# A decoder layer on eight cores: the first units' loads, one small early read, and the order of the high and low halves

## The chip, the cores and the metric

The kernel runs on the 8 NeuronCores of one Trainium2 chip. Each core computes one of 8 batch elements with a program of its own; no data goes between the cores, and each reads all weights from HBM. The time is in device microseconds and is that of the slowest core. Several executions of a kernel agree within about 0.3%.

## The reference

Each batch element has 128 rows (tokens) of 512 numbers. The layer has three parts, each followed by a residual sum and a LayerNorm:

```python
qkv = silu(x @ qkv_w.T)                      # 32 heads of 128, q, k and v
scores = (q @ k.T) * decay(head)             # linear attention, causal, in blocks of 32 rows
attn = scores @ v                            # (the blocks chained by a state with the same decay)
y = sigmoid(x @ gate_w.T) * norm_w * rms_normalised(attn)
x = layernorm(x + y @ out_w.T)
# cross-attention: 32 query heads, 8 key/value heads, rotary positions, mask, softmax
x = layernorm(x + softmax(mask(rope(x @ Wq) @ rope(ctx @ Wk).T / sqrt(128))) @ (ctx @ Wv) @ Wo)
# gated feed-forward, int32 weights with scales, 1376 hidden
x = layernorm(x + (silu(x @ w_gate.T) * (x @ w_up.T)) @ w_down.T)
```

All of it is fp32. Over the 128 rows of one batch element the chained blocks are the same as one causal product of 128 by 128 with a decay table for each head, and that is how the kernel computes it.

## The kernel before

**Units.** The weights are cut into units of 512 x 512 fp32 (1 MB; 128 partitions of 8 KB, four chunks `k` of 2 KB each). `_stream` gives their order: for each group `g` of four heads q, k, v, gate and, from group 1 on, the output product of the group before (`out`); then the cross-attention (`kx`, `vx`, `qx`, `outx`), then the feed-forward. Units 0 to 3 are q, k, v and gate of group 0. Unit 4, the fifth, is q of group 1; unit 5 is its k, 6 its v, 7 its gate; unit 8 is `out` of group 0, and unit 9, the tenth, is q of group 2.

**Loads.** SyncE issues one load per unit, in order, into a ring of 8 slots (L392); unit n waits until TensorE has used unit n - 8 (L387). `PIECES` cuts the first units' loads by chunks: unit 0 comes whole, units 1 to 4 in two pieces of 4 KB rows, each with a semaphore of its own. All loads go to the same 16 DMA engines, each of which moves eight of the 128 rows. ScalarE issues the load of x before everything else (L502), and some small ones after it.

**High and low halves.** Where a unit is not in `WHOLE`, it is split: ScalarE copies the weights to fp32r (`w_hi`, L444), VectorE subtracts (`w_lo`, L676), and TensorE does three fp32r products (hi x hi, lo x hi, hi x lo) for each chunk, six matmuls for a half unit. Both copy and subtract by half units of two chunks; half 2n is the first of unit n, half 2n + 1 the second, so halves 8 and 9 are unit 4, 16 and 17 unit 8, 18 and 19 unit 9. The units in `WHOLE` are multiplied in fp32 straight from the loaded data, each chunk by one matmul that the trace records as two. Units 0 to 3 are whole.

**What sets the order.** Each engine has a program written out in order. ScalarE and VectorE put the copies and subtractions between their other work by two tables, `HI_AHEAD` and `LO_AHEAD`: ahead of the named step, all halves below the given number that aren't yet done are done first, and each of them waits for its load. A later step of the engine can't overtake them. In the kernel before, `("probs", 0): 9` puts half 8's subtraction ahead of the decay product of group 0.

**The steps of a group**, by engine: TensorE projects q (L1056), turns `z` of the group before, projects k, turns q (L1149), projects v, turns k, projects gate, does the scores (L1171), the `out` unit of the group before, and the scores times v (`y_ps`, L1183). ScalarE empties the banks: the square of `y_ps` (`square`, L469), `q_sb` and `k_sb` with SiLU (L458), the high half of y (`z_hi`), `q_t` from the turned q (`copy_turned`, L463), `v_sb`, and `gate` (L548). VectorE does `z` (gate times `y_ps`, L697), y (L709), its low half (L719), `k_t` (L836), and the decay product `probs` (L850). The scores need `q_t` and `k_t`; `y_ps` needs `probs` and `v_sb`; the turn of `z` needs the square.

**The start.** TensorE runs `keep_clock` matmuls on zeros (L1189) until x and the first weights are there. ScalarE computes the 32 decay tables (L507). Around the end of the attention part (L558 to 566) ScalarE loads another table of functions. In the cross-attention the order is similar; there `outx` units multiply `yx_hi` and `yx_lo` (split) or `yx_full` (whole), made from `y_ps` by L582, L944 or L579, and `yx_lo` of head group 6 stands behind the last softmax's `normalise` on VectorE.

Of the kernel before, what the change touches and what calls it, by code (L numbers as in the profile page):

```python
# [26 lines left out]
P = 128  # L27
# [82 lines left out]
WHOLE = {UNIT[name] for name in (("q", 0), ("k", 0), ("out", 7), ("outx", 0), ("outx", 1), ("outx", 6), ("outx", 7), ("qx", 0), ("kx", 1), ("v", 0), ("gate", 0))}  # L110
SPLIT = [n for n in range(len(UNITS)) if n not in WHOLE]

COPIED = [n for n in range(len(UNITS)) if n not in WHOLE or n >= FFN_START]

PIECES = {n: [slice(0, 2), slice(2, 4)] for n in range(5)}
PIECES[0] = [slice(0, KC)]
# [15 lines left out]
def wholes_before(kind, g):  # L132
# [6 lines left out]
HI_AHEAD = {("gate", 0): 9, ("square", 0): 10, ("q", 1): 12, ("y_hi", 0): 14, ("turned_q", 1): 17, ("v", 1): 19,  # L139
            ("gate", 1): 20, ("square", 1): 21, ("q", 2): 23, ("y_hi", 1): 26, ("turned_q", 2): 27, ("v", 2): 28,  # L140
            ("square", 2): 32, ("y_hi", 2): 35, ("v", 3): 41, ("gate", 3): 42, ("q", 4): 43, ("y_hi", 3): 44,
            ("k", 4): 47, ("gate", 4): 50, ("square", 4): 53, ("q", 5): 54, ("k", 5): 55, ("turned_q", 5): 59,
            ("v", 5): 60, ("square", 5): 63, ("q", 6): 65, ("y_hi", 5): 66, ("turned_q", 6): 68, ("gate", 6): 72,
            ("square", 6): 74, ("q", 7): 75, ("y_hi", 6): 76, ("v", 7): 79, ("square", 7): 83, ("load_exp", 0): 84,
            ("y_hi", 7): 89, ("x_hi", 1): 90, ("x_full", 1): 92, ("turned_qx", 0): 95, ("turned_qx", 0): 95,
            ("exps", 0): 97, ("turned_probs", 0): 101, ("exps", 1): 102, ("turned_probs", 1): 106,
            ("exps", 2): 107, ("turned_kx", 1): 108, ("turned_probs", 3): 109, ("exps", 4): 113,
            ("turned_probs", 5): 116, ("exps", 6): 121, ("turned_probs", 6): 122, ("turned_probs", 7): 123,
            ("load_silu", 0): 125, ("x_hi", 2): 127, ("f_gate", 0): 128, ("f_gate", 1): 131, ("mid_hi", 0): 134,
            ("f_gate", 2): 137, ("mid_hi", 1): 138}  # L150

LO_AHEAD = {("probs", 0): 9, ("z", 0): 10, ("norm_w", 0): 11, ("y", 0): 12, ("y_lo", 0): 14, ("k_t", 1): 16,
            ("probs", 1): 19, ("z", 1): 21, ("y", 1): 23, ("y_lo", 1): 26, ("k_t", 2): 27, ("rows", 0): 28,
            ("z", 2): 30, ("y", 2): 32, ("y_lo", 2): 35, ("k_t", 3): 36, ("probs", 3): 39, ("z", 3): 41,
            ("y", 3): 42, ("y_lo", 3): 44, ("k_t", 4): 47, ("probs", 4): 49, ("z", 4): 51, ("y", 4): 52,
            ("y_lo", 4): 54, ("k_t", 5): 57, ("probs", 5): 59, ("z", 5): 62, ("y", 5): 64, ("k_t", 6): 68,
            ("probs", 6): 69, ("cap", 1): 72, ("y", 6): 73, ("y_lo", 6): 77, ("ctx_lo", 0): 79, ("z", 7): 83,
            ("y_lo", 7): 84, ("rotated_kx", 0): 85, ("residual", 0): 86, ("x_lo", 1): 91, ("qx", 1): 92,
            ("sined_qx", 1): 95, ("normalise", 0): 97, ("normalise", 1): 101, ("normalise", 2): 105,
# [22 lines left out]
def build(nc, x_t, x_rows, ctx_t, pos, mask, weights, ffn_weights, ffn_scales, norm_w, decay, rope_table, consts, out):  # L182
# [43 lines left out]
    sin_q = sb("sin_q", [P, 2, 64])  # L226
    cap = sb("cap", [P, SEQ])
    cst = sb("cst", [P, P + 4])
    nw = sb("nw", [P, HEADS])
    scales = sb("scales", [P, 3])  # L230
    pos_i = sb("pos_i", [P, 1], INT32)
    pos_f = sb("pos_f", [P, 1])
# [144 lines left out]
    with nc.Block() as block:  # L377
# [642 lines left out]
        def _(pe):  # L1020
# [169 lines left out]


            pe.wait_ge(zeros_set, 1)
            keep_clock(11, squares, width=DIM // 2)


            pe.wait_ge(x_in, 16)
# [257 lines left out]
```

## Time and profile before

| | |
|---|---|
| Runs shown | 270.13, 269.53, 269.3 us; median 269.53 |
| Profiled execution | 271.29 us; span of its slowest core (3) 269.5 us |
| Spans of all cores | 264.6 to 269.5 us |
| TensorE (PE) busy | 258.0 us, 96% |
| VectorE (DVE) busy | 214.5 us, 80% |
| ScalarE (ACT) busy | 186.6 us, 69% |
| Copies of high halves, L444 | 116, mean 1039 ns |
| Subtractions of low halves, L676 | 116, mean 1203 ns |
| Loaded from HBM | 72.44 MB, mean 270 GB/s |
| Chain that ended last | PE 75%, issue 11%, DMA 8%, DVE 3%, SP's queue 2% |

The page is of the slowest core of one execution; times in the trace count from the first instruction of that core. The chain of waits goes back from the last instruction, at each step to what released it. A timeline row gives start, duration, engine, line, operation, output and inputs, and in brackets how long the engine was idle before and what released it; rows of matmuls overlap, because they are pipelined. PEclk is the granted share of TensorE's full clock.

### The profile page before, as it was taken

The page shows a single profiled execution, that of the slowest core. Times are in us where ns is not written, and L with a number is a line of the kernel's source. Part 1 is how long each engine was busy: PE and PEld are TensorE (multiplying, and loading weights), DVE is VectorE, ACT ScalarE, POOL GpSimd, SP SyncE. Part 2 cuts the span into 40 slices and gives each one's busy share as a digit, 9 for nine tenths or more (in the row PEclk, how much of TensorE's full clock was granted, in tenths as well). Part 3 has the DMA queues.
Part 4 walks back from the last instruction along what each step waited for, and adds up shares of the span by engine and source line. Part 5 has one row for each costly group of instructions (what it writes and reads, how often), then busy time and mean ns, then how long its engine had stood idle before and what let it go on. Part 6 is the DMA issues. An engine that isn't in the chain of part 4 may idle for free.

```text
span 269.5 us, 3498 instructions; the slowest of 8 cores (264.6 to 269.5 us)
## 1 busy us (share of the span) xinstructions
PE 258.0 (96%) x1231; PEld 199.6 (74%) x1231; DVE 214.5 (80%) x288; ACT 186.6 (69%) x324; POOL 8.7 (3%) x16
## 2 busy tenths in 40 slices
PE   7998699999999999999999999989999999999992
PEld 6553588888888888888888766757776787578982
DVE  1100689897997979999789798999899995799784
ACT  8711678887796986988867647399578496664920
POOL 0000000001510000000000000000000000000000
PEclk9999799999999999999999999999999999999999
DMA  6999999999999999999999979958385677383001
GB/s 161 267 269 328 326 328 342 333 338 344 336 336 343 345 333 340 327 341 336 336 342 340 328 254 332 359 210 300 120 272 201 233 286 255 111 308 120 2 0 39
DMA packets 12001, 72.93 MB, mean 271 GB/s; under 512 B 1728, under 2 KB 2240, under 8 KB 4048
## 3 DMA queue, kind: packets, MB, share of 16 engines
q1 hardware_dynamic: 11376, 72.29, 80.1%
q10 hardware_dynamic: 576, 0.35, 0.6%
q8 instruction: 10, 0.16, 0.2%
q0 software_dynamic: 32, 0.07, 0.1%
q14 instruction: 7, 0.06, 0.1%
HBM read 72.44 MB, written 0.26 MB: 270 GB/s over the span
## 4 chain that ended last, share of the span: by engine, by line
PE 75%; issue 11%; DMA 8%; DVE 3%; SPq 2%; ACT 1%; POOLq 0%; POOL 0%; DVEq 0%
PE proj L1056 40%; PE acc L1056 16%; DMA raw<-weights 8%; PE turned_ps L1149 7%; PE y_ps L1183 3%; PE y_ps L1279 3%; PE scores_ps L1264 2%; PE scores_ps L1171 2%; SPq L392 2%; DVE w_lo L676 1%; PE scores_ps L1113 1%; ACT w_hi L444 0%; PE proj L1113 0%; PE y_ps L1113 0%; DVE pb L933 0%
## 5 line engine op out<-in xcount | busy, mean ns | idle before, releaser
L676 DVE TENSOR_TENSOR w_lo<-raw,w_hi 128x1024 fp32r<-128x1024 f32 (+2 forms) x116 | 135.2, 1203 | 11.3 <-ACT w_hi L444 11.0
L444 ACT ACTIVATE w_hi<-raw 128x1024 fp32r<-128x1024 f32 (+2 forms) x116 | 114.9, 1039 | 5.9 <-DMA raw<-weights 5.6
L1056 PE MATMUL proj<-w_hi,x_hi 128*128 128x512 f32 (+1 forms) x164 | 69.9, 427 | 0.0
L1056 PE MATMUL proj<-w_lo,x_hi 128*128 128x512 f32 (+1 forms) x164 | 64.2, 391 | 0.0
L1056 PE MATMUL proj<-w_hi,x_lo 128*128 128x512 f32 (+1 forms) x164 | 50.7, 390 | 0.0
L1056 PEld LDWEIGHTS proj<-w_hi,x_hi 128*128 128x128 f32 x164 | 31.3, 191 | 6.5 <-issue 1.6
L1056 PEld LDWEIGHTS proj<-w_hi,x_lo 128*128 128x128 f32 x164 | 30.9, 189 | 6.8
L1056 PEld LDWEIGHTS proj<-w_lo,x_hi 128*128 128x128 f32 x164 | 31.3, 191 | 6.3 <-issue 1.4
L1056 PE MATMUL proj<-raw,x_raw 128*128 128x512 f32 x40 | 18.2, 597 | 0.1
L591 ACT ACTIVATE pb<-pb,neg_max 128x128 f32<-128x128 f32 x32 | 12.5, 391 | 5.4 <-DVE neg_max L926 5.4
L1056 PEld LDWEIGHTS proj<-raw,x_raw 128*128 128x128 f32 x40 | 7.2, 189 | 8.2 <-issue 6.5
L1183 PE MATMUL y_ps<-v_sb,probs 128*128 128x128 f32 x64 | 8.9, 285 | 3.8 <-DVE probs L850 3.8
L1183 PEld LDWEIGHTS y_ps<-v_sb,probs 128*128 128x128 f32 x64 | 8.6, 197 | 5.1 <-DVE probs L850 4.6
L836 DVE COPY k_t<-turned_ps 128x512 f32<-128x512 f32 x8 | 5.5, 686 | 7.9 <-PE turned_ps L1149 7.9
L1056 PE MATMUL acc<-w_hi,y_hi 128*128 128x512 f32 x28 | 11.5, 412 | 0.0
L1056 PE MATMUL acc<-raw,yx_full 128*128 128x512 f32 x24 | 11.1, 592 | 0.0
L469 ACT ACTIVATE squares<-y_ps 128x512 f32<-128x512 f32 x8 | 4.8, 598 | 9.1 <-PE y_ps L1183 9.0
L1056 PE MATMUL acc<-w_lo,y_hi 128*128 128x512 f32 x28 | 10.9, 390 | 0.0
L458 ACT ACTIVATE q_sb<-proj 128x512 f32<-128x512 f32 x8 | 4.8, 598 | 8.8 <-PE proj L1056 8.8
L697 DVE SCALAR_TENSOR_TENSOR z<-gate,y_ps 128x512 f32<-128x512 f32 x8 | 5.5, 688 | 6.6 <-ACT squares L469 6.6
L1189 PE MATMUL y_ps<-squares 128*128 128x256 f32 x26 | 8.4, 492 | 1.4 <-DVE squares L786 1.4
L463 ACT ACTIVATE qx_t<-turned_ps 128x512 f32<-128x512 f32 x8 | 4.7, 591 | 6.9 <-PE turned_ps L1149 6.8
(168 smaller groups left out, 370.6 us busy)
## 6 DMA issues: line engine op xcount, KB each, us to landing
raw<-weights SPq DMA_DIRECT2D x56, 1024.0 KB, 14.5
raw<-ffn_weights SPq DMA_DIRECT2D x6, 1024.0 KB, 5.8
raw<-weights SPq DMA_DIRECT2D x8, 512.0 KB, 16.4
raw<-ffn_weights SPq DMA_DIRECT2D x2, 704.0 KB, 4.8
raw<-ffn_weights SPq DMA_DIRECT2D x1, 768.0 KB, 4.2
x_raw<-x_t ACTq DMA_DIRECT2D x1, 256.0 KB, 8.1
ctx_raw<-ctx_t SPq DMA_DIRECT2D x1, 256.0 KB, 13.8
x_res<-x_rows SPq DMA_DIRECT2D x1, 256.0 KB, 15.3
```

The lines of the kernel that those rows point to most:

```text
L392: sp.dma_start(dst, src).then_inc(piece_in[n][j] if n in PIECES else raw_in[n % RING], 16)
L444: nc.scalar.activation(dst, src, ACT.Copy).then_inc(hi_done, 1)
L591: last = nc.scalar.activation(pb[i % 2][:, h, :], pb[i % 2][:, h, :], ACT.Exp, bias=neg_max[i % 2][:, h:h + 1], accum_out=row_sum[i % 2][: ...
L676: nc.vector.tensor_tensor(slot_rows(w_lo, n, rows), src, slot_rows(w_hi, n, rows).bitcast(FP32), ALU.subtract).then_inc(lo_done, 1)
L697: nc.vector.scalar_tensor_tensor(out=z[:, :], in0=gate[:, :], scalar=1.0, in1=y_ps[:, :], op0=ALU.add, op1=ALU.mult).then_inc(gated, 1)
L836: nc.vector.tensor_copy(k_t[:, :, :], turned_bank(("k", g))[:, :, :]).then_inc(turned_free(("k", g)), 1)
L1056: ins = nc.tensor.matmul(bank, left, right, start=(first and m == 0), stop=(last and m == len(high + low) - 1))
L1149: last = nc.tensor.transpose(turned_bank(name)[0:source.shape[-1], c, :], source, ident)
L1171: last = nc.tensor.matmul(scores_ps[:, h, :], k_t[:, h, :], q_t[:, h, :], start=True, stop=True)
L1183: last = nc.tensor.matmul(y_ps[:, cols], probs[:, h, :], v_sb[:, cols], start=True, stop=True)
L1189: nc.tensor.matmul(bank[:, 0:width], tensor[:, 0:P], tensor[:, 0:width], start=True, stop=True)
L1279: nc.tensor.matmul(y_ps[:, :], vx[:, i, :], p_t[:, :, :], start=True, stop=True).then_inc(y_done, 1)
```

## The change

Five things. `PIECES`: units 0 and 1 are loaded in four pieces each, one chunk of 2 KB rows per load, instead of one and two loads. A small load is added on ScalarE's queue right behind that of x: the first 64 bytes (16 numbers) of each of the 128 rows of unit 4, into a tile that nothing reads; ScalarE waits for it at the end of the attention part. `LO_AHEAD` has no entry for the decay product of group 0 any more, so that no subtraction stands before it; both tables get new numbers throughout, and on ScalarE `v_sb` of group 0 now comes behind half 8. Unit `outx` 6 is no longer whole. The first `keep_clock` issues 10 matmuls instead of 11 (the trace records each as two).

```diff
-WHOLE = {UNIT[name] for name in (("q", 0), ("k", 0), ("out", 7), ("outx", 0), ("outx", 1), ("outx", 6), ("outx", 7), ("qx", 0), ("kx", 1), ("v", 0), ("gate", 0))}
+WHOLE = {UNIT[name] for name in (("q", 0), ("k", 0), ("out", 7), ("outx", 0), ("outx", 1), ("outx", 7), ("qx", 0), ("kx", 1), ("v", 0), ("gate", 0))}
 SPLIT = [n for n in range(len(UNITS)) if n not in WHOLE]
 
+FIRST_SPLIT = SPLIT[0]
 COPIED = [n for n in range(len(UNITS)) if n not in WHOLE or n >= FFN_START]
 
-PIECES = {n: [slice(0, 2), slice(2, 4)] for n in range(5)}
-PIECES[0] = [slice(0, KC)]
+PIECES = {0: [slice(k, k + 1) for k in range(KC)], 1: [slice(k, k + 1) for k in range(KC)],
+          2: [slice(0, 2), slice(2, 4)], 3: [slice(0, 2), slice(2, 4)], 4: [slice(0, 2), slice(2, 4)]}
...
-HI_AHEAD = {("gate", 0): 9, ("square", 0): 10, ("q", 1): 12, ("y_hi", 0): 14, ("turned_q", 1): 17, ("v", 1): 19,
-            ("gate", 1): 20, ("square", 1): 21, ("q", 2): 23, ("y_hi", 1): 26, ("turned_q", 2): 27, ("v", 2): 28,
...
+HI_AHEAD = {("v", 0): 9, ("gate", 0): 10, ("square", 0): 12, ("q", 1): 14, ("k", 1): 17, ("turned_q", 1): 20,
+            ("gate", 1): 21, ("square", 1): 23, ("q", 2): 25, ("y_hi", 1): 26, ("k", 2): 27, ("v", 2): 29,
...
-LO_AHEAD = {("probs", 0): 9, ("z", 0): 10, ("norm_w", 0): 11, ("y", 0): 12, ("y_lo", 0): 14, ("k_t", 1): 16,
-            ("probs", 1): 19, ("z", 1): 21, ("y", 1): 23, ("y_lo", 1): 26, ("k_t", 2): 27, ("rows", 0): 28,
...
+LO_AHEAD = {("z", 0): 10, ("norm_w", 0): 11, ("y", 0): 12, ("y_lo", 0): 14, ("k_t", 1): 16, ("probs", 1): 18,
+            ("z", 1): 21, ("y", 1): 22, ("y_lo", 1): 25, ("k_t", 2): 26, ("rows", 0): 28, ("z", 2): 30,
...
+    touched = sb("touched", [P, 16])
...
+    touch_in = sem("touch_in")
...
             act.dma_start(x_raw[:, :, :], x_t).then_inc(x_in, 16)
+            act.dma_start(touched[:, :], weights[FIRST_SPLIT, :, 0:16]).then_inc(touch_in, 16)
             act.preload_act_table(ACT.Exp)
...
             last_g = GROUPS - 1
             square(last_g)
+            act.wait_ge(touch_in, 16)
             ahead(("load_exp", 0))
...
             pe.wait_ge(zeros_set, 1)
-            keep_clock(11, squares, width=DIM // 2)
+            keep_clock(10, squares, width=DIM // 2)
```

The lines of the tables that are left out move single steps by one to five halves. Those that the text speaks of further: `("normalise", 7): 117` and `("yx_lo", 7): 123` in `LO_AHEAD`.

## Rows read from the trace of the kernel before

**Rows 1.** Span of each core, with the mean granted TensorE clock.
```profile
core 3: 269.5 us, clock 0.993
...
core 5: 266.2 us, clock 0.999
```

**Rows 2.** Chain that ended last, core 3: start us, us, what.
```profile
3.94 0.46 SPq L392
...
4.44 0.69 SPq L392
...
5.17 21.45 DMA raw<-weights
...
226.01 1.39 PE acc L1056 x6
...
230.36 1.72 PE acc L1056 x4
```

**Rows 3.** Timeline of core 3: start us, us, engine line op, [idle before <-releaser].
```profile
21.56 0.60 ACT L458 ACTIVATE v_sb<-proj 128x512 f32<-128x512 f32 x1 [4.40 <-PE proj L1056]
...
22.25 3.60 PE L1056 MATMUL proj<-raw,x_raw 128*128 128x512 f32 x8
...
26.64 1.06 ACT L444 ACTIVATE w_hi<-raw 128x1024 fp32r<-128x1024 f32 x1 [4.48 <-DMA raw<-weights]
...
29.61 1.58 PE L1183 MATMUL y_ps<-v_sb,probs 128*128 128x128 f32 x8 [3.76 <-DVE probs L850]
...
30.84 0.77 PE L1056 MATMUL proj<-w_hi,x_hi 128*128 128x512 f32 x1
...
33.81 0.39 PE L1056 MATMUL proj<-w_lo,x_hi 128*128 128x512 f32 x1
```

**Rows 4.** Windows, core 3, then 0: length, PE, PEld, DVE, ACT, POOL busy, PEclk, DMA, GB/s.
```profile
6.00:10.00 4.00, 3.94 (x16) 2.74 (x15) 0.00 (x0) 3.98 (x16) 0.00 (x0) 1.00 0.89 211
10.00:16.00 6.00, 6.00 (x17) 2.55 (x16) 0.69 (x1) 1.47 (x3) 0.00 (x0) 1.00 0.99 310
18.00:22.00 4.00, 3.94 (x17) 2.19 (x16) 0.69 (x1) 0.44 (x1) 0.00 (x0) 1.00 0.98 199
22.00:28.00 6.00, 3.85 (x12) 1.59 (x11) 0.27 (x1) 1.52 (x3) 0.00 (x0) 1.00 1.00 390
28.00:48.00 20.00, 18.39 (x88) 15.44 (x89) 17.57 (x19) 15.19 (x21) 0.00 (x0) 0.91 1.01 329
...
16.00:22.00 6.00, 6.00 (x26) 3.51 (x25) 0.69 (x1) 0.94 (x2) 0.00 (x0) 1.00 0.92 192
```

**Rows 5.** Loads issued at 3.94 and 4.44 us, core 3: KB each, us to landing.
```profile
raw<-weights SPq DMA_DIRECT2D x1, 512.0 KB, 16.8
...
raw<-weights SPq DMA_DIRECT2D x1, 512.0 KB, 18.5
```

**Rows 6.** Timeline of core 3, order of copies around the scores of group 1.
```profile
31.81 1.99 ACT L444 ACTIVATE w_hi<-raw 128x1024 fp32r<-128x1024 f32 x2
...
34.97 0.60 PE L1149 MATMUL turned_ps<-cst,z 128*128 128x128 f32 x4
...
41.76 0.58 ACT L463 ACTIVATE q_t<-turned_ps 128x512 f32<-128x512 f32 x1
...
44.03 1.06 ACT L444 ACTIVATE w_hi<-raw 128x1024 fp32r<-128x1024 f32 x1 [0.74 <-DMA raw<-weights]
...
44.56 0.83 PE L1171 MATMUL scores_ps<-q_t,k_t 128*128 128x128 f32 x6
```

**Rows 7.** Timeline of core 0, the same place.
```profile
39.93 1.05 PE L1171 MATMUL scores_ps<-q_t,k_t 128*128 128x128 f32 x8
40.05 1.06 ACT L444 ACTIVATE w_hi<-raw 128x1024 fp32r<-128x1024 f32 x1 [0.82 <-DMA raw<-weights]
```

**Rows 8.** Timeline of core 3, start of TensorE.
```profile
1.45 7.39 PE L1189 MATMUL y_ps<-squares 128*128 128x256 f32 x22 [1.45 <-DVE squares L786]
```

**Rows 9.** Windows, core 3, end of the attention part.
```profile
220.00:239.00 19.00, 18.95 (x88) 13.31 (x87) 14.06 (x22) 13.98 (x30) 0.00 (x0) 1.00 0.65 215
```

## What is predicted, and why

> **What bounds the kernel now.** I read the spans of the cores first, then the chain of waits, the windows, and the timeline around each place that the diff touches. The time is that of the slowest core. In the profiled execution that is core 3, with 269.5 us; the next slowest is core 5 with 266.2 [rows 1]. The execution itself took 271.29 us, so 1.8 us lie outside the span; the median shown is 269.53, and I carry the change worked out in the profile over to it.
>
> On core 3 the chain begins with weight loads: the load issued at 5.17 us, the first piece of the fifth unit (q of group 1, the first unit that is split into high and low halves), lands 21.45 us later, at 26.62 [rows 2]. ScalarE copies its high half (26.64, 1.06 us), VectorE subtracts the low half, and only then comes the decay product, so TensorE stands idle for 3.76 us before `y_ps` at 29.61 and starts q of group 1 at 30.84 [rows 3]. That first matmul takes 0.77 us, against 0.39 for one at 33.81, and over 28 to 48 us the granted clock is 0.91 [rows 3, 4]: after this idle time TensorE runs for a while at its lower level (1.2 instead of 2.4 GHz). From there to 238 us the chain is TensorE almost without a gap. So what shifts the first 45 us shifts the end, and what shortens a product later shortens the end.
>
> The weight stream has a slow stretch of its own: 199 GB/s from 18 to 22 us on core 3, then 390, then 329 in the long run; on core 0 it is 192 from 16 to 22 [rows 4]. It lies where the fourth unit ends and the fifth begins. Second piece of the fourth unit and first piece of the fifth: the piece before them lands at 3.94 + 16.8 = 20.7, they at 4.44 + 18.5 = 22.9 and 26.6 [rows 2, 5]. Two times 512 KB take 5.9 us; at 329 GB/s they would take 3.2.
>
> **The change part by part.**
>
> The decay product ahead of the low half. It can now run as soon as the scores are there. But `v_sb` goes behind the copy of half 8 on ScalarE (it was ready at 21.56 + 0.60), so `y_ps` still waits for the fifth unit: 26.64 + 1.06 + 0.60 + 0.05 = 28.35 instead of 29.61, 1.26 us earlier [rows 3]. The idle time before it falls from 3.8 to 2.5 us, and the low clock may go with it, worth about 1.2 us more on core 3. Whether this reaches the end depends on what is late next, below.
>
> The new order of copies. ScalarE now makes more copies before it empties a bank. Behind it in its queue:
> - `square` of group 0 waits for halves 10 and 11. With the landings of now, their copies run 31.81 to 33.8 [rows 6], then about 1.5 us for the square and `z`: 35.3, 0.3 later than `z` is turned now (34.97).
> - `k_sb` of group 1 goes behind half 16 (ninth unit).
> - `q_t` of group 1 goes behind halves 17, 18 and 19, so behind the tenth unit's landing; before it was behind half 16. That unit lands at 44.0 on core 3: the copy at 44.03 is released by the DMA, after 0.74 us idle. `q_t` is copied at 41.76 now, and the scores that need it run at 44.56 [rows 6]. In the new order: 44.0 + 2.0 (two copies) + 0.6 (`q_t`) + 0.05 = 46.65. TensorE would wait 2.1 us longer. Core 0: landing 40.05, scores at 39.93 [rows 7], so 2.8 later.
>
> Hence the scores of group 1 are the gate through which everything goes, and the gains of the first part are hidden behind it: without an earlier tenth unit the early part loses 2.1 us on core 3. Let D be the time by which the tenth unit lands earlier. The early part then changes by 2.1 - D, as long as TensorE isn't the bound itself: its products allow those scores no earlier than about 41.2 (the gate product ends at 22.25 + 3.60 = 25.85 [rows 3]; then 1 us for `y_ps`, 2.75 for q by two halves of 1.39 [rows 2], 2 for waiting on `z`, and from its turn to the scores 44.56 - 34.97 = 9.6 [rows 6]).
>
> D, from the read of 64 bytes of each row of the fifth unit. The trace has no such read. If the slow stretch belongs to the first access to these rows, and the read takes it away without paying for it elsewhere, the two pieces land at the steady pace: D = 5.9 - 3.2 = 2.7; at the pace of 390 GB/s that follows now [rows 4] they would take 2.7, and D is 3.2. By the mean rate, (329 - 199) x 4 / 329 = 1.6 us. If the same time is only spent earlier, or the stretch has another cause, D = 0; below that I see it only if both stretches are paid, by 1 us or so. I take 2.7: it is what the landings show, and it is the slowest DMA engine that sets a landing, not the mean rate.
>
> The Trainium skill (HBM Reference, Specifications) says that the two cores of a pair share their HBM, about 358 GB/s each with both streaming. By it the mended stretch would run at no more than that, and D would be (358 - 199) x 4 / 358 = 1.8 us. The steady 329 agrees; the 390 right after the slow stretch [rows 4] does not.
>
> Units 0 and 1 in four pieces each. Eight loads of 256 KB instead of one of 1 MB and two of 512 KB; SP issues five more, at 0.46 to 0.69 us each [rows 2], some 2.7 us, and all later loads of the first eight units move back by that. They land 15 to 20 us after issue, so this is covered while that backlog stands; without it, it would cost 2.7. TensorE can start on a quarter of unit 0, and x may land earlier, its packets standing beside shorter rows. But the clock-keeping matmuls fill TensorE until 8.84 (1.45 + 7.39) [rows 8], and one fewer of 11 saves 0.3 to 0.7 us. This gain also ends at the wait for the fifth unit. To the end: 0.
>
> The Trainium skill (DMA: Bandwidth & Descriptors, Rules for kernel authors) wants at least 1 MiB per DMA for full bandwidth. By it the pieces would slow the stream. Here 512 KB pieces do 310 GB/s from 10 to 16 us, hardly less than the 1 MB loads later [rows 4].
>
> The read's issue on ScalarE's queue, taken at the 0.46 us of a load's issue on SP [rows 2], delays the table load and the 32 decay tables by one issue; the decay product needs only the first four, 20 us later. Its semaphore wait stands at the end of the attention part: 0.
>
> Unit outx 6 split instead of whole. TensorE: half of a whole unit takes 1.72, half of a split one 1.39 [rows 2]; two halves, -0.67 us, and here TensorE is the bound. By the page's means it adds two copies (2 x 1.04 us, ScalarE), two subtractions (2 x 1.20) and one `yx_lo` (about 0.7) on VectorE. That is busy 14.06 of 19 us from 220 to 239 [rows 9], so it fits; its cost if it doesn't is up to 1 us, since the last `yx_lo` stands behind the last softmax. I take -0.7. The other moves in the orders of both engines while TensorE has no gap: 0, with +-0.5.
>
> **Sum.** 2.1 - 2.7 - 0.7 = -1.3 us on core 3: its 269.5 becomes 268.2, the profiled time 271.29 becomes 270.0, and the median 269.53 becomes 268.2. The other cores, with 266.2 at most and about 2.8 - 2.7 - 0.7 by core 0's rows, stay below.
>
> **Rivals.**
> - Slower: D near 0. ScalarE waits for the tenth unit with `q_t` behind it: 2.1 - 0.7 = +1.4, so 270.9. It decides below D = 1.4, and gives over 0.3% slower below D = 0.6. For it: nothing in the trace ties the slow stretch to a first access; it begins at 16 us on core 0, where the fourth unit is still landing, and there is a second one (211 GB/s from 6 to 10 us on core 3 [rows 4]) at another unit, which the read doesn't touch. The read may pay there what it saves later. Against: on core 3 the stretch falls squarely on the first loads of these rows [rows 5].
> - No change: half of the stretch goes, D about 1.4: 269.5. The mean-rate figure (1.6) points here: the stream catches up at 390 GB/s after the stretch anyway, and a stretch that is gone takes the catching up with it.
> - Faster still: the short rows calm the first slow stretch too, D near 5. Then TensorE bounds on core 3: 41.2 instead of 44.56 and the 0.7 are -4.1. But the other cores gain only 5 - 2.8 + 0.7 = 2.9 and less, so core 5 ends near 264, and the time is 264 + 1.8, some 266.
>
> **How the numbers follow.** Forecast 0.42, slower 0.30, no change 0.20, faster still 0.08. A measurement of this kernel tells about 0.3% (0.8 us) from no change: faster is below 268.7 and slower above 270.3. That gives faster 0.50, same 0.20, slower 0.30. The forecast's own range is 267.2 to 269.0; for 8 in 10 I take in the slower case up to D a little below 0 and most of the fastest: 266.2 to 271.2.
>
> **What would show it.** Each step in the trace of the changed kernel: the fifth unit's first piece landing before 24.5 us on core 3 and no rate near 200 GB/s from 16 to 22 us (D); the tenth unit landing near 41; a gap on TensorE before the scores of group 1, released by the copy of `q_t`; the decay product right behind the scores of group 0, but `y_ps` released by `v_sb`; outx 6 as two times six matmuls without a gap. The forecast is wrong if the slow stretch stays, or if ScalarE doesn't wait for the tenth unit ahead of `q_t`.

## The result

The changed kernel takes 281.36 us (median of 5 runs) where the kernel before takes 270.13 in the same comparison: a ratio of 1.045, with a 95% interval of 1.042 to 1.049. Forecast were 268.2 us and a range that ends at 271.2. The change costs some 4.5%. The profiled execution of the changed kernel took 281.36 us; its slowest core is core 2. In some executions, whatever the kernel, cores of a die run at a granted clock of 0.9 or less and the time is 288 us or more; these are left out of the ratios and of the times below, and where the traced execution is one of them (four_moved, late_fix) only its cores at 0.988 or more are read. Spans and mean granted clocks, as in [rows 1]:

```profile
core 1: 273.8 us, clock 0.999
core 2: 279.6 us, clock 0.981
```

Even the fastest core, whose clock is granted in full, is 4.3 us slower than the slowest core before. I cut both executions at five matmul starts, the same in every kernel, and take differences. The starts are from the timelines: scores of group 1 (self-attention), the turn of `z` of group 7, the turn of the first softmax `pb`, the scores of the fifth cross group, and the scores of the last.

| us | to scores(1) | to `z`(7) turned | to first `pb` turned | to cross scores 5 | to last scores | to the end | span |
|---|---|---|---|---|---|---|---|
| before, core 3 | 44.56 | 107.36 | 26.17 | 21.17 | 25.26 | 44.98 | 269.5 |
| before, core 0 | 39.93 | 107.56 | 26.19 | 21.17 | 25.28 | 44.97 | 265.1 |
| after, core 2 | 44.90 | 109.32 | 28.09 | 24.88 | 26.97 | 45.44 | 279.6 |
| after, core 1 | 41.28 | 109.30 | 28.06 | 24.42 | 25.28 | 45.46 | 273.8 |

From the second column on, the two cores of the kernel before agree within 0.2 us, so a difference there is the program's, or that of the granted clock behind it. Core 2 of after against core 3 of before: +0.34, +1.96, +1.92, +3.71, +1.71, +0.46, together +10.1. Nearly all of it comes after the first 45 us, and the first 45 us are where I had looked.

The chain of waits of the changed kernel, core 2 (start us, us, what):

```profile
16.53 25.81 DMA raw<-weights
42.36 2.01 ACT w_hi L449 x2
44.37 0.49 ACT q_t L468
44.90 1.16 PE scores_ps L1178 x8
...
108.13 1.04 ACT w_hi L449
109.17 0.48 ACT k_sb L463
...
149.08 3.79 ACT w_hi L449 x4
152.87 0.58 ACT squares L474 x2
153.47 0.70 DVE z L704
...
178.28 0.77 ACT pb L598 x4
179.04 1.89 ACT w_hi L449 x2
180.93 0.39 ACT pb L598 x2
...
181.56 0.70 DVE pb L940
...
204.29 0.48 ACT yx_hi L589
204.77 1.89 ACT w_hi L449 x2
206.66 0.49 ACT qx_t L468
207.19 1.77 PE scores_ps L1271 x8
...
238.35 0.95 ACT w_hi L449
239.29 0.49 ACT yx_hi L589
239.81 0.70 DVE yx_lo L951
240.55 1.66 PE acc L1063 x6
```

Six times the chain leaves TensorE for the same pattern: ScalarE copies high halves (`w_hi`, 1 to 4 of them, 0.95 us each), then does a step of 0.2 to 0.6 us for which TensorE waits. The first of these is the wait of `q_t` that I forecast. The second, at 109 us, is `("k", 5): 60`; between 93 and 108 us the chain runs over VectorE and ScalarE, but TensorE is idle only 0.25 us there. The other four are entries of the new `HI_AHEAD`: `("square", 7): 86`, `("exp3", 0): 101`, `("turned_qx", 4): 110`, `("yx_hi", 6): 123`. In the kernel before, the chain from 31 to 238 us was TensorE nearly throughout.

What the gaps measure on TensorE, in the timeline of after, core 2 (idle us before the instruction, and what ended it):

```profile
44.90 1.16 PE L1178 MATMUL scores_ps<-q_t,k_t 128*128 128x128 f32 x8 [0.19 <-ACT q_t L468]
...
154.22 0.66 PE L1156 MATMUL turned_ps<-cst,z 128*128 128x128 f32 x4 [1.48 <-DVE z L704]
...
182.31 0.66 PE L1156 MATMUL turned_ps<-cst,pb 128*128 128x128 f32 x4 [2.66 <-DVE pb L940]
...
207.19 1.77 PE L1271 MATMUL scores_ps<-kx_t,qx_t 128*128 128x128 f32 x8 [1.95 <-ACT qx_t L468]
...
240.55 0.50 PE L1063 MATMUL acc<-w_hi,yx_hi 128*128 128x512 f32 x1 [0.56 <-DVE yx_lo L951]
```

and the only row with such a gap on core 3 of the kernel before, from 145 to 230 us:

```profile
178.09 0.66 PE L1149 MATMUL turned_ps<-cst,pb 128*128 128x128 f32 x4 [0.76 <-DVE pb L933]
```

So a gap of 0.76 grows by 1.90 us, and gaps of 1.48, 1.95 and 0.56 are new. That is 5.9 us of the 10.1. All eight cores of the changed kernel have these four gaps within 0.02 us. Most of the rest is TensorE's granted clock behind the two gaps in the middle (windows of after, core 2; then core 1; columns as in [rows 4]):

```profile
184.00:188.00 4.00, 4.00 (x8) 1.77 (x8) 3.97 (x7) 2.37 (x10) 0.00 (x0) 0.62 0.33 76
...
207.00:211.00 4.00, 3.81 (x14) 3.10 (x15) 2.48 (x5) 3.54 (x6) 0.00 (x0) 0.57 0.57 238
```

```profile
205.00:209.00 4.00, 4.00 (x11) 1.82 (x10) 3.97 (x6) 3.83 (x12) 0.00 (x0) 1.00 0.33 131
```

On core 2 the granted clock falls to its lower level (1.2 GHz) for part of these 4 us; on core 1, with the same 1.95 us gap, it stays at 1.00. The stretch that follows the second gap takes 26.97 us on core 2 and 25.28 on core 1, so that fall costs 1.7 us; three of the eight cores have it. The first fall shows in the stretch between the two gaps: 24.88 us on core 2, where 21.17 of before and the gap of 1.95 make 23.12, so 1.8 us. Seven cores have that one. Against core 1, which keeps its clock, they lose only 0.5 us by it, because core 1 runs into another gap of 1.08 us at 186 us (below, at four_moved).

### The profile page after: what moved, and what is told of

Same layout as the page of the kernel before. It is cut to its first block, busy times and chain, and to the rows that moved or that the text cites. A ratio compares the mean times of both kernels' runs of the same rounds, so it can differ in the third digit from the quotient of the medians.

```text
span 279.6 us, 3514 instructions; the slowest of 8 cores (273.8 to 279.6 us)
## 1 busy us (share of the span) xinstructions
PE 261.8 (94%) x1233; PEld 201.3 (72%) x1233; DVE 216.9 (78%) x291; ACT 189.6 (68%) x326; POOL 9.6 (3%) x16
## 4 chain that ended last, share of the span: by engine, by line
PE 57%; DMA 13%; issue 11%; ACT 10%; DVE 7%; SPq 1%; POOLq 0%; POOL 0%; DVEq 0%
PE proj L1063 30%; PE acc L1063 13%; DMA raw<-weights 13%; ACT w_hi L449 6%; PE turned_ps L1156 5%; DVE w_lo L683 3%; PE scores_ps L1271 3%; PE y_ps L1286 2%; PE scores_ps L1178 2%; PE y_ps L1190 2%; ACT pb L598 2%; SPq L397 1%; DVE neg_max L933 1%; PE scores_ps L1120 1%; DVE z L704 0%
## 5 line engine op out<-in xcount | busy, mean ns | idle before, releaser
L683 DVE TENSOR_TENSOR w_lo<-raw,w_hi 128x1024 fp32r<-128x1024 f32 (+2 forms) x118 | 137.4, 1204 | 4.0 <-ACT w_hi L449 3.7
L449 ACT ACTIVATE w_hi<-raw 128x1024 fp32r<-128x1024 f32 (+2 forms) x118 | 117.8, 1042 | 15.2 <-DMA raw<-weights 14.9
L1063 PE MATMUL proj<-w_hi,x_hi 128*128 128x512 f32 (+1 forms) x164 | 70.7, 431 | 0.6 <-DVE w_lo L683 0.6
L598 ACT ACTIVATE pb<-pb,neg_max 128x128 f32<-128x128 f32 x32 | 12.5, 391 | 11.2 <-DVE neg_max L933 11.2
L1271 PEld LDWEIGHTS scores_ps<-kx_t,qx_t 128*128 128x128 f32 x64 | 8.7, 202 | 3.6 <-ACT qx_t L468 2.8
L1271 PE MATMUL scores_ps<-kx_t,qx_t 128*128 128x128 f32 x64 | 9.3, 291 | 1.9 <-ACT qx_t L468 1.9
L857 DVE TENSOR_TENSOR probs<-scores_ps,decay_sb 128x512 f32<-128x512 f32 x8 | 5.5, 691 | 6.4 <-PE scores_ps L1178 6.4
L1063 PE MATMUL acc<-w_hi,yx_hi 128*128 128x512 f32 x20 | 9.6, 478 | 0.6 <-DVE yx_lo L951 0.6
L436 POOL TENSOR_TENSOR inv<-var_eps,power 128x1 f32<-128x1 f32 x4 | 3.1, 774 | 196.6 <-DVE var_eps L765 118.8
```

The source lines that it names most:

```text
L449: nc.scalar.activation(dst, src, ACT.Copy).then_inc(hi_done, 1)
L598: last = nc.scalar.activation(pb[i % 2][:, h, :], pb[i % 2][:, h, :], ACT.Exp, bias=neg_max[i % 2][:, h:h + 1], accum_out=row_sum[i % 2][: ...
L683: nc.vector.tensor_tensor(slot_rows(w_lo, n, rows), src, slot_rows(w_hi, n, rows).bitcast(FP32), ALU.subtract).then_inc(lo_done, 1)
L857: nc.vector.tensor_tensor(probs[:, :, :], scores_ps[:, :, :], decay_sb[:, g * GROUP:(g + 1) * GROUP, :], ALU.mult).then_inc(scores_out, 1)
L1063: ins = nc.tensor.matmul(bank, left, right, start=(first and m == 0), stop=(last and m == len(high + low) - 1))
L1271: last = nc.tensor.matmul(scores_ps[:, h, :], qx_t[:, h, :], kx_t[:, i, :], start=True, stop=True)
```

## The experiments

Kernels sent together share the runs of the kernel before. Where a comparison has too few runs for an interval, the runs are named. Some kernels have only one or two.

**tables_old** undoes both tables and keeps the rest of the change.

```diff
-HI_AHEAD, LO_AHEAD   # of the changed kernel
+HI_AHEAD, LO_AHEAD   # of the kernel before
```

> The changed kernel with both order tables as they were before; the pieces, the early read, one keep_clock matmul fewer and the split outx 6 stay. Theory 'late order': the 11 us come from copies that the new tables put ahead of the last square, of a softmax step and of q_t copies after 145 us, so this kernel lands at 269 to 271.5 us. Rival 'loads': the pieces and the early read disturb the weight stream and every later copy waits for it, so it stays at 277 or more. Rival 'split': the added copies and subtractions of outx 6 cost it, then 275 or more, with the gap only after 215 us.

Measured: 279.9 us, ratio 1.027 (1.017 to 1.037). By its number this is the rival 'split', and the trace says why. VectorE and TensorE of core 5, the slowest:

```profile
231.21 5.76 DVE L681 TENSOR_TENSOR w_lo<-raw,w_hi 128x1024 fp32r<-128x1024 f32 x5
236.89 0.68 DVE L949 TENSOR_TENSOR yx_lo<-y_ps,yx_hi 128x512 fp32r<-128x512 f32 x1
...
237.63 0.79 PE L1061 MATMUL acc<-w_hi,yx_hi 128*128 128x512 f32 x1 [5.62 <-DVE yx_lo L949]
```

With outx 6 split there is a `yx_lo` of group 6, and the old entry `("yx_lo", 6): 123` puts five subtractions ahead of it: TensorE stands for 5.62 us. In the kernel before no such step exists and the entry acts on `yx_lo` of group 7. The old table and the split don't fit together, so this kernel measured a fault of my own making and says nothing yet on the order.

**late_old** has the new tables up to `("gate", 7)` and `("z", 7)` and the old ones behind.

```diff
-HI_AHEAD ... ("square", 7): 86, ...   LO_AHEAD ... ("z", 7): 80, ...    # of the changed kernel
+HI_AHEAD ... ("square", 7): 83, ...   LO_AHEAD ... ("z", 7): 83, ...    # from here on as before
```

> The changed kernel with the tables as before only from the square of group 7 (ScalarE) and z of group 7 (VectorE) on; the early part keeps the new order. Theory 'late order': the early part costs 0.3 to 1.4 us at the scores of group 1 and some 0.5 to 1 up to 145 us, the rest is gone: 270.5 to 273 us. Rival 'early order': the early part leaves the ring of slots behind and the late stalls follow from it: 277 or more.

Measured: 282.2 us, ratio 1.038 (1.033 to 1.043). It has the same `("yx_lo", 6): 123` and tells nothing by itself.

**tables_new** is the kernel before with both new tables, and nothing else of the change.

```diff
-HI_AHEAD, LO_AHEAD   # of the kernel before
+HI_AHEAD, LO_AHEAD   # of the changed kernel
```

> The kernel before with both new tables and nothing else of the change; outx 6 stays whole. Theory 'late order': 279 to 283 us, the whole loss without pieces and read. Rival 'loads': 270 to 273. With the scores of group 1 about 2 us later than in the kernel before on all cores, since the tenth unit lands no earlier.

Measured: 281.3 us, ratio 1.035 (1.033 to 1.037). The tables alone carry most of the loss: 9.3 us in the medians, where the whole change costs 11.2 in its own comparison. The two intervals (1.033 to 1.037 and 1.042 to 1.049) don't meet, so up to one per cent comes with the rest of the change. The scores of group 1 start 2.6 us later than in the kernel before in the mean of the eight cores (43.5 against 40.8). TensorE's two gaps in the middle stand in it as in the changed kernel (core 0; the gap of 1.48 is there too, that of 0.56 is not):

```profile
181.74 0.68 PE L1151 MATMUL turned_ps<-cst,pb 128*128 128x128 f32 x4 [2.66 <-DVE pb L935]
206.62 1.16 PE L1266 MATMUL scores_ps<-kx_t,qx_t 128*128 128x128 f32 x8 [1.95 <-ACT qx_t L465]
```

**no_touch** is the changed kernel without the early read.

```diff
-            act.dma_start(touched[:, :], weights[FIRST_SPLIT, :, 0:16]).then_inc(touch_in, 16)
...
-            act.wait_ge(touch_in, 16)
```

> The changed kernel without the early read of the fifth unit and its wait. If the read does nothing (the slow stretch of the loads is still in the trace of the changed kernel): 281 us within 0.8, and the landings of the fifth and tenth unit as with it. If it costs: 279 or less. If it helps a part: 282.5 or more and the fifth unit's first piece over 1 us later.

Measured: 282.4 us, ratio 1.041 (1.035 to 1.048), against 1.045 with the read, the intervals overlapping. Nor do the landings move: ScalarE's first copy of the fifth unit starts at 24.2 us in the mean of eight cores with the read, at 23.8 without it, and at 24.2 in the kernel before; that of the tenth unit at 41.0, 40.6 and 41.1. On core 3 it starts at 22.19 us with the read and at 23.07 without it, where [rows 3] have 26.64. The slow stretch is there with and without it; windows of after and of no_touch, core 2, beside the 199 GB/s of [rows 4]:

```profile
18.00:22.00 4.00, 4.00 (x17) 2.21 (x16) 0.69 (x1) 0.00 (x0) 0.00 (x0) 1.00 1.03 214
```

```profile
18.00:22.00 4.00, 4.00 (x16) 2.07 (x15) 0.69 (x1) 0.00 (x0) 0.00 (x0) 1.00 1.00 199
```

**old_fix** is tables_old with the mismatched entry mended.

```diff
-             ("yx_lo", 4): 113, ("normalise", 6): 115, ("normalise", 7): 116, ("yx_lo", 6): 123,
+             ("yx_lo", 4): 113, ("normalise", 6): 115, ("normalise", 7): 116, ("yx_lo", 7): 123,
```

> The changed kernel with both tables as before, except that the steps of LO_AHEAD that stood behind ("yx_lo", 6): 123 stand behind ("yx_lo", 7): 123, since outx 6 is split here; it keeps the pieces, the early read, ten keep_clock steps and the split outx 6, and so undoes only the new order. Theory (the order of the tables carries the loss, and the 6 us that tables_old lost after 227 us were its subtractions ahead of yx_lo of group 6): 1.5 to 4 us below tables_old's gap, ratio to the kernel before 0.992 to 1.004, 270 to 273 us where the kernel before takes 271.9, and no gap of TensorE over 1 us after 222 us. Rival (pieces, read or the split cost something of their own): ratio 1.01 or more. Rival (the tables_old gap has another place): ratio stays at 1.02 to 1.03 with the milestones of tables_old up to 220 us.

Measured: ratio 1.007 (1.000 to 1.013), its runs at 270.8 to 271.9 us beside 268.1 to 270.4 of the kernel before. That lies between the theory (up to 1.004) and its rival (1.01 or more). The greater part of the loss is gone with the new order, and TensorE has a gap over 1 us left (1.16, waiting for a subtraction near 230 us, as in split6 below). Pieces, read, one `keep_clock` step fewer and the split together cost about 1.8 us in the mean, with an interval that begins at 0; 0.8 of them are in the last stretch (45.8 us).

**late_fix** is late_old with the same entry mended.

```diff
-             ... ("yx_lo", 6): 123,
+             ... ("yx_lo", 7): 123,
```

> As old_fix, but with the new tables up to ("gate", 7) and ("z", 7), and the old ones from ("square", 7) and ("z", 7) on. It tells the early part of the new order from the late part. Theory (most of the loss is made by four late entries, each a group's copies put ahead of a short step that TensorE waits for): 1 to 3 us above old_fix, ratio 1.003 to 1.015. Rival (the loss is spread evenly over all 130 halves): 4 to 6 us above old_fix, ratio about 1.02. Rival (the early part alone decides): within 2 us of the changed kernel, ratio 1.035 or more.

Measured: ratio 1.017 (1.009 to 1.025), runs at 274.0 and 274.1 us; a little above the range of the theory by the ratio, within it by the distance to old_fix. The mean of its runs is 2.9 us above that of old_fix: the price of the early part of the new order. What is left to the changed kernel's ratio, 1.045 - 1.017 = 0.028 or some 7.5 us, is the late part. It is taken from two comparisons and known to some 2 us only.

**four_moved** is the changed kernel with the four late entries moved.

```diff
-("square", 7): 86 ... ("exp3", 0): 101, ("turned_probs", 0): 102
+("square", 7): 83 ... ("turned_probs", 0): 101, ("exps", 1): 102
...
-("turned_qx", 4): 110, ("turned_probs", 3): 113 ... ("yx_hi", 6): 123, ("turned_probs", 7): 124
+("turned_probs", 3): 110, ("exps", 4): 113 ... ("turned_probs", 7): 123
```

> The changed kernel with four places of HI_AHEAD changed and nothing else: ("square", 7) has 83 halves ahead instead of 86; ("exp3", 0): 101 becomes ("turned_probs", 0): 101 and ("exps", 1): 102; ("turned_qx", 4): 110 becomes ("turned_probs", 3): 110 and ("exps", 4): 113; ("yx_hi", 6): 123 becomes ("turned_probs", 7): 123. Theory (at these four places copies of weights stand ahead of a square, an exponential, the turned queries and yx_hi; the milestones grow by 1.4, 3.2, 3.5 and 1.3 us there, the falls of the granted clock behind the gaps included): up to 9.4 us less than the changed kernel, of which I expect 6 to 9, ratio 1.008 to 1.022. Rival (the gaps only show that TensorE is ahead of its loads or of the other engines, and move elsewhere): under 3 us less, ratio 1.03 or more.

Measured: 275.1 us in one run, 5.7 above the mean of the kernel before (269.4) and so a ratio of about 1.021. In the changed kernel's comparison the medians are 11.2 apart, so some 5.5 us come back, a little less than the 6 to 9 I expected, while the ratio is within the range. Its four cores that can be read agree within 0.05 us in each stretch from the second on. Its stretches on core 2, one of them, in the order of the table above, are 44.76, 107.94, 26.17, 22.52, 25.28 and 45.23: against the same core of the changed kernel -0.1, -1.4, -1.9, -2.4, -1.7 and -0.2, so 7.7 us of that core's span come back by moving four places of a table. All of TensorE's gaps over 0.2 us that are left in it from 146 to 242 us:

```profile
178.87 0.66 PE L1155 MATMUL turned_ps<-cst,pb 128*128 128x128 f32 x4 [0.76 <-DVE pb L939]
186.40 1.16 PE L1270 MATMUL scores_ps<-kx_t,qx_t 128*128 128x128 f32 x8 [1.08 <-ACT qx_t L467]
```

The first is that of the kernel before. The second belongs to a fifth entry, `("turned_qx", 2): 106`. It stands on core 1 of the changed kernel as well (1.08 us) and not on core 2, where the low clock behind the gap of 2.66 us makes TensorE late enough not to wait.

**probs_only** is the kernel before with the decay product of group 0 ahead of all low halves.

```diff
-LO_AHEAD = {("probs", 0): 9, ("z", 0): 10, ...
+LO_AHEAD = {("z", 0): 10, ...
```

> The kernel before with one entry less: ("probs", 0): 9 is gone from LO_AHEAD, so that the decay product of group 0 stands ahead of all low halves and nothing else changes. Theory (this step is 1.3 to 3 us of y_ps of group 0, but the loads of the tenth unit set the scores of group 1): within 0.3 us, ratio 0.997 to 1.001. Rival (TensorE keeps what it wins at y_ps): 1 to 1.5 us faster, ratio 0.994 to 0.996. Rival (it puts nine subtractions behind an instruction that waits for the scores and so delays the low parts): 1 us slower or more, ratio 1.004.

Measured: ratio 1.002 (0.995 to 1.009), so nothing that can be told. `y_ps` of group 0 starts at 24.7 to 25.7 us on its eight cores, where it starts at 26.1 to 29.6 in the kernel before; the scores of group 1 start at 38.9 to 42.8 against 39.6 to 44.6. In the mean of eight cores `y_ps` comes 1.8 us earlier and the scores only 0.6, so most of what TensorE wins is gone by then.

**two_late** puts two of the four late entries into the kernel before.

```diff
-("turned_probs", 0): 101, ("exps", 1): 102 ... ("turned_probs", 3): 109, ("exps", 4): 113
+("exp3", 0): 101, ("turned_probs", 0): 102 ... ("turned_qx", 4): 110, ("turned_probs", 3): 113
```

> The kernel before with two places of HI_AHEAD as in the changed kernel: ("turned_probs", 0): 101 and ("exps", 1): 102 become ("exp3", 0): 101 and ("turned_probs", 0): 102, and ("turned_probs", 3): 109 and ("exps", 4): 113 become ("turned_qx", 4): 110 and ("turned_probs", 3): 113. The reverse of the middle of four_moved. Theory (each puts copies ahead of a short ScalarE step for which TensorE waits at once): the stretch from the first to the fifth group's scores of the cross attention, 27.3 us on every core of the kernel before, becomes 31.5 to 32.9 us, and the time 4.2 to 5.6 us more, ratio 1.015 to 1.021. Rival (only the whole new table makes TensorE run out of work, single entries find slack): under 1.5 us, ratio below 1.006.

Measured: 276.2 and 276.9 us where the kernel before took 271.0 to 273.0 (mean 271.9), so +4.7 us. The gaps appear where the entries stand, on all eight cores and with the same sizes (timeline of core 2):

```profile
177.64 0.66 PE L1149 MATMUL turned_ps<-cst,pb 128*128 128x128 f32 x4 [2.66 <-DVE pb L933]
202.40 1.16 PE L1264 MATMUL scores_ps<-kx_t,qx_t 128*128 128x128 f32 x8 [1.95 <-ACT qx_t L463]
```

and ScalarE's side of the first, on core 2:

```profile
173.89 0.39 ACT L591 ACTIVATE pb<-pb,neg_max 128x128 f32<-128x128 f32 x1
...
174.28 1.99 ACT L444 ACTIVATE w_hi<-raw 128x1024 fp32r<-128x1024 f32 x2
176.17 0.39 ACT L591 ACTIVATE pb<-pb,neg_max 128x128 f32<-128x128 f32 x1
```

Two copies stand between the third exponential and the fourth; the softmax of the group can't go on without the fourth. The two cores also separate gap and clock. Core 3 takes 28.08 and 23.07 us for the third and fourth stretch of the table, 1.9 and 1.9 above the kernel before: the gaps and no more. Core 2 takes 28.09 and 24.76; its granted clock falls behind the gap, and 1.7 us come on top:

```profile
178.00:182.00 4.00, 4.00 (x9) 1.70 (x8) 4.00 (x7) 1.98 (x8) 0.00 (x0) 0.57 0.51 203
```

**q_late** puts the copies of halves 17 to 19 ahead of `q_t` of group 1 in the kernel before.

```diff
-("turned_q", 1): 17, ("v", 1): 19, ("gate", 1): 20, ("square", 1): 21
+("turned_q", 1): 20, ("square", 1): 21
```

> The kernel before with ("turned_q", 1): 17, ("v", 1): 19 and ("gate", 1): 20 of HI_AHEAD become ("turned_q", 1): 20, so that three more high halves, those of the tenth unit among them, stand ahead of the copy q_t of group 1. It measures the term of my forecast for the wait of q_t by itself. Theory (the wait is the price of the early part of the new order): the scores of group 1 start 1 to 2.1 us later on the cores whose tenth unit lands late, ratio 1.004 to 1.008. Rival (the copies of q_t and k_t find their cover, and the early loss comes from other entries): within 0.5 us, ratio 1.002 or less.

Measured: 274.6 us in one run, against the mean of 271.9: +2.7 us, more than the theory's 1.004 to 1.008. The scores of group 1 start at 43.7 to 45.3 us on all eight cores, where seven of the kernel before start them at 39.6 to 41.1 and only core 3 at 44.56. The wait, on core 2 (ScalarE, then TensorE):

```profile
41.73 2.00 ACT L443 ACTIVATE w_hi<-raw 128x1024 fp32r<-128x1024 f32 x2 [0.70 <-DMA raw<-weights]
43.64 0.58 ACT L462 ACTIVATE q_t<-turned_ps 128x512 f32<-128x512 f32 x1
...
44.27 1.16 PE L1170 MATMUL scores_ps<-q_t,k_t 128*128 128x128 f32 x8 [2.93 <-ACT q_t L462]
```

The entry makes every core wait for the tenth unit. A core whose tenth unit lands late anyway, as core 3's in [rows 6], loses least.

**split6** splits outx 6 in the kernel before.

```diff
-WHOLE = {... ("outx", 1), ("outx", 6), ("outx", 7), ...}
+WHOLE = {... ("outx", 1), ("outx", 7), ...}
...
-             ... ("yx_lo", 6): 123,
+             ... ("yx_lo", 7): 123,
```

> The kernel before with outx 6 split, and ("yx_lo", 6): 123 of LO_AHEAD at ("yx_lo", 7). Theory from old_fix (from the scores of the last group to the end its cores take 45.8 us where those of the kernel before take 45.0): the split gives nothing back and costs 0.8 us in that stretch, ratio 1.003. Rival, my forecast: the product has four matmuls of 0.39 us fewer in whole form, 0.7 us less, ratio 0.997.

Measured: 272.2 and 273.6 us against 271.0 to 273.0, too few runs for a verdict on the time. The stretches decide: on core 1 the fifth takes 25.58 and the last 45.75 us, 0.3 and 0.8 above the kernel before, and on the other seven cores the same within 0.2 us, so the split costs 1.1 us there and gives nothing back. The place, on TensorE of core 1:

```profile
227.76 0.47 PE L1056 MATMUL acc<-w_hi,yx_hi 128*128 128x512 f32 x1 [1.17 <-DVE w_lo L676]
```

TensorE waits for a subtraction: VectorE has no room at this place.

**pieces_only** loads the first two units in four pieces each.

```diff
-PIECES = {n: [slice(0, 2), slice(2, 4)] for n in range(5)}
-PIECES[0] = [slice(0, KC)]
+PIECES = {0: [slice(k, k + 1) for k in range(KC)], 1: [slice(k, k + 1) for k in range(KC)],
+          2: [slice(0, 2), slice(2, 4)], 3: [slice(0, 2), slice(2, 4)], 4: [slice(0, 2), slice(2, 4)]}
```

> The kernel before with only the first two units in four pieces of 2 KB rows each. Theory (what is left of old_fix's gap after the split of outx 6 is due to the pieces, as the first core reaches the scores of group 1 as early as before but more cores are late): the start of these scores over the cores within 0.3 us of before at the median and 1 to 3 us later on the cores that fall behind, ratio 1.002 to 1.005. Rival, my forecast: nothing, ratio 0.999 to 1.001. Rival (finer pieces let the first products start earlier): y_ps of group 0 1 us earlier and ratio 0.996.

Measured: 271.4 us in one run, within the 271.0 to 273.0 of the kernel before. Four of its cores start the scores of group 1 at 42.2 us or later (up to 44.57) and four at 38.9 to 39.3. The slowest is where core 3 of the kernel before is (44.56), though more cores are late. The stream is not slower (windows of core 3, beside 310 and 329 GB/s in [rows 4]):

```profile
10.00:16.00 6.00, 5.79 (x15) 2.35 (x14) 0.69 (x1) 1.49 (x3) 0.00 (x0) 1.00 1.06 328
...
28.00:48.00 20.00, 18.39 (x88) 15.36 (x89) 17.58 (x19) 15.54 (x21) 0.00 (x0) 0.91 1.00 335
```

The Trainium skill (DMA: Bandwidth & Descriptors, Rules for kernel authors) asks for batches of at least 1 MiB per DMA; here the stream that begins with eight pieces of 256 KB, queued one behind the other, keeps the pace: 328 GB/s from 10 to 16 us, where the last of them land, and 335 in the long run, when loads are 1 MB again.

None of the twelve is measurably faster than the kernel before, which stays the best.

## Why the prediction was wrong

**The step that failed** is the last clause of the part on outx 6: "The other moves in the orders of both engines while TensorE has no gap: 0, with +-0.5." I read "no gap" off the trace of before as if it were slack of ScalarE. It was the property of an order in which copies stand where nothing is urgent. ScalarE is busy for 69% of the span, but a copy holds its queue for 0.95 us and a step behind it for 0.2 to 0.6, and TensorE waits for the chain of these small steps. Four entries moved copies ahead of such a step. The term was some 5.5 to 7.5 us: 7.5 by the ratios of the changed kernel and late_fix, 5.5 by the time of four_moved's one run, 7.7 by the span of core 2. On TensorE the gaps are 5.9 us (1.48, 1.90, 1.95, 0.56), and the fall of the granted clock behind two of them is 1.8 and 1.7 on the cores that have it, part of which another gap would have taken there. The gap of 0.56 isn't of the tables alone: tables_new, with outx 6 whole, has the same entry and no such gap. two_late shows that two of these entries suffice for +4.7 us, four_moved that without the four most of the loss is gone. I had worked through the entries of the first two groups one by one and given the other hundred one sentence. The same reading was possible there. ScalarE in the timeline of before, core 3:

```profile
176.62 0.39 ACT L591 ACTIVATE pb<-pb,neg_max 128x128 f32<-128x128 f32 x1
...
177.00 1.99 ACT L444 ACTIVATE w_hi<-raw 128x1024 fp32r<-128x1024 f32 x2
```

The last exponential of the first cross group comes right ahead of two copies, and the turn of `pb` at 178.09 comes after TensorE has been idle for 0.76 us. So there was no cover at that place, and the same two copies ahead of the exponential had to cost 1.9 us.

**D, the earlier tenth unit (2.7 us taken).** This step failed as well. The stretch stays with the read (214 GB/s from 18 to 22 us) and without it (199), which I had named as a sign of being wrong; the interval of no_touch overlaps that of the changed kernel; and in the mean of eight cores the fifth and the tenth unit come no earlier (24.2 and 41.0 us with the read, 23.8 and 40.6 without). My other sign, the fifth unit before 24.5 us on core 3, came true (22.19) but shows nothing: it comes at 23.07 there without the read, and in the kernel before five other cores have it by then. The late landing that I took D from was core 3's in that one execution. The read's effect is 0 as far as these runs tell. My rival "D near 0" was the true case for this step. On the slowest cores compared, the tenth unit's copies do begin at 42.36 instead of 44.03 us, 1.7 us earlier, but in no_touch the scores on that core start at 44.49 us, 0.4 before those of the changed kernel, so this is not the read's doing. What makes the slow stretch stays open.

**The wait of `q_t` (+2.1).** Right in place and kind: the chain reads 42.36 + 2.01 + 0.49, then the scores at 44.90, as the sum had it with another landing. On all eight cores of the changed kernel the scores start 2.54 or 2.55 us after the tenth unit's first copy, while on seven of the kernel before they start ahead of it. What TensorE waits at the scores themselves is less, 0.19 us on core 2 and 0.94 at most, since it has waited before: for `z` (1.92 us on core 2, behind the two copies ahead of the square, a place for which I had 0.3), for a low half (0.57), on some cores for `k_sb`. These earlier waits don't add to it, as the scores come 2.54 us behind the tenth unit's copy either way. Wrong in what I let the wait act on. I took core 3 as the slowest and called the others safe. q_late shows that it brings all eight to 43.7 us and later. As the time is the maximum over eight cores, and which of them is late changes from run to run, its price in the time is nearer to the 2.9 us between old_fix and late_fix, or the 2.7 of q_late's one run, than to the +0.34 between the two profiled cores; in the mean of eight cores the scores start 2.7 us later than before. Of the 2.9, 0.6 lie in the second stretch (107.96 us on core 5 of late_fix against 107.36).

**outx 6 (-0.7).** The count of matmuls was right, the sign was not. "That is busy 14.06 of 19 us, so it fits" was the same error as above, a share of busy time taken for room at one place. split6 has +1.1 us in the last two stretches, with TensorE idle for 1.17 us behind a subtraction; I had named up to 1 us if it doesn't fit. Under the new tables whole and split cost the same (tables_new core 0: 45.4 us from the last scores to the end, changed kernel 45.4): the product is shorter, and the gap of 0.56 us, which only the split kernel has, takes about as much.

**The decay product, the pieces, the read's issue (0 each).** These held within the measurement: probs_only 1.002 (0.995 to 1.009), pieces_only one run among those of before, `y_ps` earlier by 1.8 us in the mean of eight cores and swallowed by the next wait. My largest rival for "slower" gave 270.9 us, by D near 0. That came true too, but it accounts for the smaller part; the larger part of the 11 us has a mechanism that none of my rivals had.

What stays open: 0.4 us in the last stretch of the kernels with the new late tables; the 1.0 us of old_fix that the last stretch doesn't explain, which may be chance; the exact size of the late term, between 5.5 and 7.5 us; and of the 2.9 us of the early part only the share of one entry was measured by itself, in one run.

## What to carry to other kernels

In an order written out by hand, each entry that moves filler work ahead of another step has to be read at its own place: how long is the filler, how long is the step behind it, and does the bounding engine already wait there. A busy share of 69%, or an engine without gaps, says nothing on that. Here a gap of about 2 us on TensorE cost its length, and on some cores up to 1.8 us more by the granted clock behind it. And where the time is a maximum over cores, a wait that spares the slowest core still costs, as it takes away the others' lead.

## What the runs showed of the hardware

The same gap has two prices. Behind 2.66 us of idle TensorE, the granted clock was 1.00 on one core (two_late core 3) and 0.57 over the next 4 us on another (core 2), in the same execution of the same program; the second paid 1.7 us more. The slow stretch of the load stream between 16 and 22 us is in all the kernels whose windows were read (before, after, no_touch, pieces_only, old_fix, probs_only), whatever the sizes of the first loads and with or without a read ahead. It comes earlier on some cores than on others, and where it comes late the fifth unit lands late: in the changed kernel it lies at 16 to 20 us on cores 1, 3, 4 and 6, whose first copy of that unit starts at 22.2 to 23.8 us, and at 18 to 22 us on cores 0, 2, 5 and 7, with 24.9 to 26.4. In the kernel before the late ones are the odd cores. In both executions the four late cores are the four slowest of the eight. This is one execution of each kernel, and why a core is late stays open. The Trainium skill (HBM Reference, Specifications) gives about 358 GB/s to each of two cores that share their memory; the core of the changed kernel moves 395 GB/s just before the stretch and 214 in it, so neither the burst nor the hole is its figure, while the long run (334) lies some 7% below it:

```profile
16.00:18.00 2.00, 2.00 (x11) 1.44 (x10) 0.00 (x0) 1.09 (x2) 0.00 (x0) 1.00 1.03 395
...
28.00:48.00 20.00, 17.32 (x78) 13.43 (x77) 14.82 (x17) 15.96 (x21) 0.00 (x0) 0.91 1.01 334
```
